# First layer of a graph network: eight quads of gathers move behind the scatters, and the tail's gates go to PSUM

### What does this kernel compute?

```python
xs, xd = x[src], x[dst]
att = sigmoid(xs @ W_att[:d] + xd @ W_att[d:] + b_att)
messages = (xs @ W_msg + b_msg) * att
aggregated = segment_sum(messages, dst, num_segments=num_nodes)
# then a GRU cell, a batch norm, x + ..., a layer norm
```

### Which lines change?

The quads ahead of the scatters go from 44 to 36, so that the tail holds 36 in place of 28. In the tail the gates, until now written to SBUF for a whole step and masked in place there by one instruction, are written block by block to PSUM and masked from there, as in the steps before the tail. For all steps the gates alternate between banks 2 and 3 (before: banks 0 to 3); the tail's quads sum into banks 0 and 1. ScalarE's small gates of a quad are moved into the gates of a later step, behind its second block.

```diff
-FIRST_QUADS = 11 * QUADS
+FIRST_QUADS = 9 * QUADS
...
-        GATE_BANKS = QUADS
+        GATE_BANKS, LAST_BANKS = (2, 3), (0, 1)
...
+        def sum_bank(q):
+            return bank[LAST_BANKS[q % 2] if q >= FIRST_QUADS else q % QUADS]
...
-                def chunk_gates(n, node):
+                def chunk_gates(n, node, quads):
...
-                    if n >= max(TAIL, 2):
-                        act.wait_ge(adj_used.sem, adj_used.at(n - 1))
...
-                    if n < TAIL:
-                        for j in range(nb):
-                            m = GATES_TO[n] + j
-                            if m >= GATE_BANKS:
-                                act.wait_ge(gate_read.sem, gate_read.at(m - GATE_BANKS + 1))
-                            act.activation(bank[m % GATE_BANKS][:, 0:width], dst_b, ACT.Sigmoid, bias=table_rows[:, b0 + j, D:ROW]).then_inc(chunk_gate.sem, 1)
-                        return
                     for j in range(nb):
-                        ins = act.activation(masked_part[n % 2][:, j * width:(j + 1) * width], dst_b, ACT.Sigmoid, bias=table_rows[:, b0 + j, D:ROW])
-                    ins.then_inc(chunk_gate.sem, 1)
+                        m = GATES_TO[n] + j
+                        if m >= 2:
+                            act.wait_ge(gate_read.sem, gate_read.at(m - 1))
+                        act.activation(bank[GATE_BANKS[m % 2]][:, 0:width], dst_b, ACT.Sigmoid, bias=table_rows[:, b0 + j, D:ROW]).then_inc(chunk_gate.sem, 1)
+                        if j == min(1, nb - 1):
+                            for q in quads:
+                                if q + 2 < RUN_QUADS:
+                                    gates(q + 2)
...
-                    chunk_gates(n, node)
+                    chunk_gates(n, node, tail_quads(n - TAIL - 2) if n >= TAIL + 2 else ())
...
-                    pe.wait_ge(c_added.sem, c_added.at((q + 1 - QUADS) * QUAD))
+                    pe.wait_ge(c_added.sem, c_added.at((q + 1 - (QUADS if q < FIRST_QUADS else len(LAST_BANKS))) * QUAD))
...
-                    dve.wait_ge(chunk_gate.sem, chunk_gate.at(GATES_TO[TAIL] + n - TAIL + 1))
-                    dve.tensor_tensor(part, part, adj_chunk[n % ADJ_IN][:, 0:nb * width], ALU.mult).then_inc(masked.sem, 1)
+                    if n >= 2:
+                        dve.wait_ge(adj_used.sem, adj_used.at(n - 1))
+                    for j in range(nb):
+                        m = GATES_TO[n] + j
+                        dve.wait_ge(chunk_gate.sem, chunk_gate.at(m + 1))
+                        dve.tensor_tensor(part[:, j * width:(j + 1) * width], bank[GATE_BANKS[m % 2]][:, 0:width],
+                                          adj_chunk[n % ADJ_IN][:, j * width:(j + 1) * width], ALU.mult).then_inc(gate_read.sem, 1)
```

More of the change, by code:

```diff
@@ L737, in build_program @@
         GATES_TO = [0]
-        for c, part in STEP_OF[:TAIL]:
+        for c, part in STEP_OF:
             GATES_TO.append(GATES_TO[-1] + (blocks_of(part, EXTRA_BLOCKS) if c in HALVES else blocks_of(part, MASK_BLOCKS))[1])
-        GATE_BANKS = QUADS
+        GATE_BANKS, LAST_BANKS = (2, 3), (0, 1)
+        assert FIRST_QUADS % len(LAST_BANKS) == 0
         ones_ps, ramp_ps = bank[EXTRA_BANKS[0]][:, 512 - SLOTS:512], bank[EXTRA_BANKS[1]][:, 512 - P:512]
@@ L771, in wait_masked @@
         def wait_masked(engine, n):
-            if n < TAIL:
+            if n < ALL_STEPS:
                 engine.wait_ge(gate_read.sem, gate_read.at(GATES_TO[n + 1]))
             else:
-                engine.wait_ge(masked.sem, masked.at(n - TAIL + 1))
+                engine.wait_ge(masked.sem, masked.at(n - ALL_STEPS + 1))
+        def sum_bank(q):
+            return bank[LAST_BANKS[q % 2] if q >= FIRST_QUADS else q % QUADS]
         def tail_quads(d):
@@ L964, in _ @@
                         gates(FIRST_QUADS + 1)
[L965 to L971, removed]
+                for d in (ALL_STEPS - TAIL - 2, ALL_STEPS - TAIL - 1):
+                    for q in tail_quads(d):
+                        if q + 2 < RUN_QUADS:
+                            gates(q + 2)
                 act.wait_ge(adj_used.sem, adj_used.at(ALL_STEPS))
@@ L997, in gathered_sums @@
                         pe.wait_ge(c_gather[s].sem, c_gather[s].at(16 * (q // QUADS + 1)))
-                        ins = pe.matmul(bank[q % QUADS][:, k * P:(k + 1) * P], G_rows[:, s, 0:D], OH[:, s, :], start=True, stop=True)
+                        ins = pe.matmul(sum_bank(q)[:, k * P:(k + 1) * P], G_rows[:, s, 0:D], OH[:, s, :], start=True, stop=True)
                     ins.then_inc(c_rows.sem, 1)
@@ L1103, in onehots_and_adds @@
                             after_adds()
-                            dve.tensor_tensor(w, w, bank[q_add % QUADS][:, k * P:(k + 1) * P], ALU.add).then_inc(c_added.sem, 1)
+                            dve.tensor_tensor(w, w, sum_bank(q_add)[:, k * P:(k + 1) * P], ALU.add).then_inc(c_added.sem, 1)
                             adds[0] += 1
```

### What does the profiler show before the change?

How to read it: one execution, slowest core, us unless ns; L and a number is a source line. 1 busy time by engine, 2 the same in 40 slices (tenths; PEclk the granted TensorE clock), 3 DMA queues, 4 the chain that set the end, 5 groups by cost and what they waited for, 6 DMA issues and landing times. The chain is left out here.

```text
span 7304.5 us, 119699 instructions
## 1 busy us (share of the span) xinstructions
PE 5532.3 (76%) x30113; PEld 4188.3 (57%) x30113; DVE 4765.3 (65%) x20815; ACT 2110.6 (29%) x5508; POOL 4989.9 (68%) x5173
## 2 busy tenths in 40 slices
PE   4674758776777767777777767789898997889897
PEld 3442434555666556666656656666665665667675
DVE  7984647466666556666736666664545556888887
ACT  1043532211111411111321111243333433545544
POOL 5777775577777477777477777647476573777774
PEclk6677878788888878888878888899999997988888
DMA  9432341577776567777557777657566663222222
GB/s 304 134 85 71 95 93 49 149 207 208 210 210 205 152 189 208 208 207 208 165 169 210 208 209 208 184 171 209 159 209 183 203 207 84 57 56 56 56 57 53
DMA packets 911599, 1151.23 MB, mean 158 GB/s; under 512 B 143137, under 2 KB 676193, under 8 KB 911009
## 3 DMA queue, kind: packets, MB, share of 16 engines
q1 hardware_dynamic: 689200, 673.54, 30.6%
q0 software_dynamic: 202464, 461.07, 23.5%
q10 hardware_dynamic: 19346, 9.66, 0.5%
HBM read 882.09 MB, written 261.74 MB: 157 GB/s over the span
## 5 line engine op out<-in xcount | busy, mean ns | idle before, releaser
L487 POOL DMA_INDIRECT G<-table_kv,idx x2496 | 2379.9, 953 | 944.7 <-issue 744.5
L1595 DVE SCALAR_TENSOR_TENSOR sums<-ramp,place,bank 128x128 f32<-128x128 f32 x2496 | 718.7, 343 | 1201.4 <-PE bank L1542 1078.7
L1533 PE MATMUL bank<-ident,G 128*128 128x128 f32 x2496 | 645.4, 336 | 731.1 <-DMA G<-table_kv,idx 723.2
L1980 POOL DMA_INDIRECT G<-table_h,src_idx x864 | 824.1, 954 | 483.9 <-issue 257.8
L1514 ACT COPY slab<-bank 128x512 f32<-128x512 f32 x624 | 365.4, 586 | 2494.5 <-PE bank L1533 2494.5
L487 POOL DMA_INDIRECT G<-table_h,idx x832 | 827.7, 995 | 302.1 <-issue 233.4
L1542 PE MATMUL bank<-qT,slab 128*128 x4992 | 920.1, 342 | 102.8 <-issue 85.9
L1533 PEld LDWEIGHTS bank<-ident,G 128*128 128x128 f32 x2496 | 385.4, 165 | 947.1 <-DMA G<-table_kv,idx 894.6
L1542 PEld LDWEIGHTS bank<-qT,slab 128*128 128x128 f32 x4992 | 807.2, 245 | 202.3 <-issue 201.5
L534 PE MATMUL bank<-OH,sums 128*128 128x128 f32 x4992 | 855.0, 327 | 75.8 <-DVE sums L523 37.5
L534 PEld LDWEIGHTS bank<-OH,sums 128*128 128x128 f32 x4992 | 769.8, 235 | 112.6 <-DVE OH L514 95.8
(11 more groups left out here) (348 smaller groups left out, 8820.1 us busy)
## 6 DMA issues: line engine op xcount, KB each, us to landing
stash<-G SPq DMA_DIRECT2D x312, 512.0 KB
sums<-stash SPq DMA_DIRECT2D x624, 256.0 KB
sums<-adjacency SPq DMA_DIRECT2D x294, 522.5 KB
adjacency<-same SPq DMA_DIRECT2D x49, 1184.0 KB, 14.5
same<-adjacency SPq DMA_DIRECT2D x90, 522.5 KB
G<-table_kv,idx POOLq DMA_INDIRECT x2496
sums<-adjacency SPq DMA_DIRECT2D x48, 408.0 KB
table_kv<-G SPq DMA_DIRECT2D x72, 256.0 KB, 2.9
```

The source lines that it names most:

```text
L487: pool.indirect_dma_start(G[:, s, 0:width], None, tab, bass.IndirectOffsetOnAxis(ap=idx[:, s:s + 1], axis=0)).then_inc(c_gather[s].sem, 16)
L1533: ins = pe.transpose(bank[q % 2][:, (s % QUAD) * P:(s % QUAD + 1) * P], G[:, s, 0:D], ident[:])
L1595: ins = dve.scalar_tensor_tensor(scratch[:, s % QUAD, :], ramp[:], place[:, bass.ds(t * SLOTS + s, 1)], bank[2 + q % 2][:, (s % QUAD) * P: ...
L1980: pool.indirect_dma_start(G[:, s, 0:D], None, table[l], bass.IndirectOffsetOnAxis(ap=src_idx[:, DENSE + t:DENSE + t + 1], axis=0)).then_in ...
```

### What were the times without the change?

| what | us |
| --- | --- |
| median of 3 runs | 7299.74 (7294.67 to 7299.81) |
| the profiled execution, its own time | 7306.32 |
| its span in the trace | 7304.5 |
| busy: TensorE / VectorE / ScalarE / GpSimd | 5532.3 / 4765.3 / 2110.6 / 4989.9 |
| L863, gathers of the first layer, x288 | 309.5, mean 1075 ns |
| L882, scatters of the first layer, x544 | 526.9, mean 969 ns |

### What did the forecast say?

GpSimd's issue queue was taken to bound the first layer until the last section's masks begin. Scatters 38 us earlier, less 7 us of tail growth, make 31 us less: 7269 us, range 7253 to 7287 us.

### Did it help?

The edit hardly moved the run time (-0.44%).

The changed kernel takes 7263.53 us (median of 6 runs, 7260.33 to 7268.11), the kernel before beside it 7295.88 us (6 runs): 32.35 us less, a ratio of 0.9956 with a 95% interval of 0.9946 to 0.9966.

The account below looks back on a forecast made before the run.

Parts of the forecast that it names:

- the 19 mask steps: Tail steps in which VectorE masks gates: forecast to take 118 us in place of 120, GpSimd limiting each to 6.2 us.
- The scatters end 38 us earlier: Ahead of the tail: 32 gathers fewer at 1.25 us make 40 us, counted as 38 us because of the adjacency zeroing.
- The cap: Start of the scatters: they also wait until the adjacency is zeroed, so 38 us is counted in place of 40.
- The tail grows by 7 us: Last scatter's end to next stage: 36 quads in place of 28 take some 212 us in place of 205.
- the ten extra steps: The 10 tail steps behind the mask steps: forecast about 62 us in place of 53.
- That GpSimd becomes the limit: Tail mask steps: GpSimd needs 6.2 us a step for 1.24 quads, against about 6.1 us for VectorE.
- The sum: Whole kernel: 38 us gained ahead of the tail minus 7 us of tail growth, 31 us less.
- The slower end: Tail: bank handovers and TensorE's lowered clock stretch 29 steps to 9 us; tail some 290 us, time about 7347; slower 0.04.
- with gates in PSUM the two engines overlap: Tail mask steps: ScalarE's gates and VectorE's mask and adds stop taking turns; a mask takes an estimated 3.3 us.

### Why was the prediction right, and where its terms were off?

The main cause: in the tail (from the end of the last scatter to the next stage) ScalarE, which makes the gates, and VectorE, which masks them, now work at the same time in place of by turns. Before, ScalarE's in-order program had a quad's small gates ahead of the next step's gates, and these small gates waited 4.36 us a step for VectorE; VectorE then waited 3.01 us for the step's gates. Now two blocks of the next step's gates are made ahead of the small gates, and the others while VectorE masks. Over the 19 mask steps VectorE's waiting for ScalarE falls from some 50 us to 5.6 us. A part goes into masking by blocks (five blocks take 3.1 us, where the mask of a whole step took 2.34 us), and a step with one quad of gathered rows goes from 7.24 us to 4.99 us. With this alone, and all gathers where they were, the next stage began 26.9 us earlier and the kernel took 7272.82 us against 7303.73 us. Moving the 32 gathers alone gave 3.7 us at the next stage and 7296.43 us against 7303.73 us. Together they gave 35.6 us, and 7263.53 us against 7295.88 us.

How much of the 26.9 us is due to the gates being made by blocks, two ahead, and how much to ScalarE's small gates being issued in a later step was not tried. Since the step's gates waited for nothing but those small gates before, their later place might do much of it alone.

- **The scatters end 38 us earlier.** Forecast: 32 gathers of 1.25 us make 40 us, capped at 38 us because the scatters also wait until the adjacency is zeroed. Measured: the last scatter ends at 942.22 us in place of 980.35 us, 38.1 us earlier. The cap is real: the first scatter waits 5.29 us for the zeroing, and with another 16 gathers taken away it waits 22.20 us and starts at the same 249.5 us.
- **The tail grows by 7 us.** Forecast: from 205 to 212 us, the 19 mask steps from 120 to 118 us, since GpSimd limits each to 6.2 us, and the ten extra steps from 53 to 62 us. Measured: from 205.0 to 207.5 us; from the first mask to the first extra step 123.2 us before and 111.9 us now (965.68 to 1077.55), and from there to the next stage 58.0 us before and 72.2 us now. So the mask steps gave back 11.3 us where 2 were forecast, and the extra steps lost 14.2 us where 9 were. The two errors partly cancel, and to that extent the sum was luck. The mask steps were sized too long: 12 gathers are already made when the first mask begins, VectorE takes 4.99 us where a step holds one quad, and a mask step came to 5.9 us on average (111.9 / 19). The extra steps were sized too short: GpSimd's gathers hold them, the last one ends at 1138.33 us, 60.8 us after the first extra step, and the next stage begins another 11.4 us later. That GpSimd becomes the limit was right: from 976.07 to 1091 us it waits for nothing, and VectorE waits some 12 us in all for gathers, where before it waited for none.
- **The sum.** Forecast: 38 - 7 = 31 us less. Measured: 35.6 us at the next stage, 32.35 us in the median, inside the range.
- **Which part earns it.** The forecast booked the 38 us to the move and let the gates keep the tail from growing. That sum is right for the two together, but says little on the parts: the move without the gates lengthens the tail by 31.6 us to 236.6 us, and the gates without the move shorten it by 26.9 us. With the gates alone VectorE never waits for a gather, so the tail has room for more of them; the move fills it. Once GpSimd is the limit on either side of the scatters, it no longer matters on which side a gather stands: with 40 quads ahead of the scatters in place of 36 the next stage began at 1149.64 us, the same to 0.11 us. What the move adds to the gates, 8.7 us at the next stage, shows in the timelines alone: the intervals of the two times, 0.9943 to 0.9973 with the gates alone and 0.9946 to 0.9966 with both, do not tell them apart.
- **The slower end** (29 steps at 9 us, because of two gate banks, two sum banks and TensorE's clock) did not come about: two gate banks cost VectorE mostly 0.2 to 0.3 us of waiting in a mask of five blocks, it waited 12.5 us for TensorE's sums of gathered rows in place of 9.5 us, and TensorE's granted clock was 0.83 to 1.00 of full speed in the 50 us windows from 950 to 1150 us (before: 0.80 to 0.97).
- **PSUM is not what helps.** Forecast: with gates in PSUM the two engines overlap. They do, but with the gates in two SBUF buffers in place of PSUM banks, block by block in the same order, the tail was 178.3 us without the move (178.1 from PSUM) and 212.1 us with it (207.5). So it is the blocks through two buffers and the later small gates together that count, and the forecast did not name the small gates.

The blocks also free GpSimd from a hold, but no run shows time gained by that. In the kernel before, the in-place mask of a whole step (2090 columns, 2.34 us) held up 18 gathers of the tail by 25.2 us in sum; with the gathers moved and the gates left as they were it was again 18 gathers and 25.2 us, though the tail was 31.6 us longer. Before, VectorE never waited for a gather in the tail; with the gathers moved it did for 4.5 us, in the extra steps. With masks of 418 columns no gather is held for longer than a block. Whether the hold would have cost time where GpSimd is the limit was not tried by itself.

### What carries over to other kernels?

When two engines take turns, look in the in-order program of the one that is waited for: a small operation that itself waits for the other engine may stand ahead of the large one. Here the cure was to cut the step into blocks that go through two small buffers and to put the small operation behind the second block; whether the buffers lay in PSUM or SBUF mattered little (178.1 and 178.3 us). Moving work out of an in-order queue gains only as far as the place that it goes to has slack on the same engine: here 16 of the 32 gathers moved gained all there was to gain. Before sizing such a move, look for the next thing that the freed queue will wait for (here the zeroing, from 5.29 us to 22.20 us).

### What did the runs show of the hardware?

An indirect gather (its row numbers lie in SBUF) issued by GpSimd while VectorE ran a mask with both inputs in SBUF did not finish until 0.80 to 0.83 us after that mask ended, though it takes 0.94 us undisturbed. This holds for all 36 gathers of over 1.2 us in the kernel before and in the kernel with the 32 gathers moved and nothing else. A gather that began 0.04 us before a mask (1024.47 against 1024.51) was not held. So the price of the hold went with the length of VectorE's instruction: up to 2.1 us with masks of 2.34 us, and 0.42 us at most with blocks of up to 0.6 us from SBUF buffers. With one input in PSUM there was none: 0.94 to 0.95 us each in the changed kernel from the first mask at 965.68 us to 1060 us. Behind that single gathers took up to 1.11 us, most of them in the extra steps; what delayed those was not tried.

The Trainium skill, page "SBUF — State Buffer", section "Who interferes with whom", says that a VectorE instruction with two SBUF inputs contends with a GpSimd instruction that reads SBUF, and one with at most one SBUF input, outside the 2-port modes, does not; the traces agree, with 3.06 us for a gather behind the first kind and 0.94 us beside the second. The same section of the Trainium skill takes it as inferred that a `tensor_tensor` leaves descriptor generation alone; here a `tensor_tensor` made 18 indirect gathers 25.2 us late in each of two kernels, and whether it held the reading of their row numbers or the making of their descriptors, no run here shows.
